# Issuing k's projection directly behind q's in a two-layer attention kernel

### Which function is being tuned?

```python
def _attention(x, ctx, wq, wk, wv, wo, bo):      # 20 heads of 64, INNER = 1280
    q = (x @ wq).reshape(B, N, HEADS, DHEAD).transpose(0, 2, 1, 3)
    k = (ctx @ wk).reshape(B, M, HEADS, DHEAD).transpose(0, 2, 1, 3)
    v = (ctx @ wv).reshape(B, M, HEADS, DHEAD).transpose(0, 2, 1, 3)
    sim = jnp.einsum('bhid,bhjd->bhij', q, k) * SCALE
    attn = jax.nn.softmax(sim, axis=-1)
    out = jnp.einsum('bhij,bhjd->bhid', attn, v)
    return out.transpose(0, 2, 1, 3).reshape(B, N, INNER) @ wo + bo
...
n = _layer_norm(x, ln1_g, ln1_b)                 # x: 32 x 128 x 160
x = x + _attention(n, n, a1_wq, a1_wk, a1_wv, a1_wo, a1_bo)
n = _layer_norm(x, ln2_g, ln2_b)
x = x + _attention(n, context, a2_wq, a2_wk, a2_wv, a2_wo, a2_bo)   # context: 32 x 128 x 256
x = _geglu_ff(_layer_norm(x, ln3_g, ln3_b), ff_w1, ff_b1, ff_w2, ff_b2) + x
# then a second cross-attention, 20 heads of 8, over tokens 0-76 and 77-127 of the context
```

### What was edited?

On TensorE, k's projection is issued directly after q's, and head 0's transposes come after k instead of between the two. On VectorE, k's copy is correspondingly put ahead of the copy of head 0's transposes. No instruction is added or removed.

```diff
@@ TensorE, step s of layer a
                     if s < PAIRS and (a, s) != (0, 0):
                         into_a(A_AT["q", a, s], f"q{a + 1}", slice(s * P, (s + 1) * P), norm=1 if (a, s) == (1, 0) else None)
-                    if LAG_T <= s < PAIRS + LAG_T:
-                        p_transposes(a, s - LAG_T, 0)
                     if s < PAIRS and (a, s) != (0, 0) and (a == 0 or s >= K_AHEAD):
                         keys(a, s)
                     if a == 0 and PAIRS <= s < PAIRS + K_AHEAD:
                         keys(1, s - PAIRS)
+                    if LAG_T <= s < PAIRS + LAG_T:
+                        p_transposes(a, s - LAG_T, 0)
@@ VectorE, step s of layer a
+                    if s < PAIRS and (a, s) != (0, 0) and (a == 0 or s >= K_AHEAD):
+                        k_copy(a, s)
+                    if a == 0 and PAIRS <= s < PAIRS + K_AHEAD:
+                        k_copy(1, s - PAIRS)
                     if (a, s - LAG_T, 0) in T_BY_DVE:
                         t_copy(a, s - LAG_T, 0)
-                    if s < PAIRS and (a, s) != (0, 0) and (a == 0 or s >= K_AHEAD):
-                        k_copy(a, s)
                     if a == 0 and s - 1 in SPLIT_LATER:
                         split_chunks(s - 1)
-                    if a == 0 and PAIRS <= s < PAIRS + K_AHEAD:
-                        k_copy(1, s - PAIRS)
```

### Where does the old version spend its time?

One profiled execution on the slowest core, in us unless ns is written; L12 is line 12 of the kernel. 1 busy time (PEld: TensorE's weight loads), 2 busy tenths in 40 slices (PEclk: granted clock), 3 DMA queues, 4 the chain that ended last, 5 costly groups with the idle time before them and its releaser, 6 DMA issues.

```text
span 271.2 us, 5522 instructions; the slowest of 8 cores (266.2 to 271.2 us)
## 1 busy us (share of the span) xinstructions
PE 248.5 (92%) x1994; PEld 205.3 (76%) x1994; DVE 154.2 (57%) x349; ACT 144.1 (53%) x486; POOL 126.9 (47%) x140
## 2 busy tenths in 40 slices
PE   1679769999999989989999999999989998899994
PEld 1557548788888878768888888897868987677763
DVE  1852376755555775725545544454293339699863
ACT  1625542766664552347855555545244357676770
POOL 2364090777770886402733553433272793873000
PEclk9979959999999999999999999999997999999999
DMA  5689964532330000300100000000000000000000
GB/s 120 199 199 238 262 175 116 182 85 87 85 88 0 0 2 0 109 2 1 37 2 0 2 0 2 1 2 0 2 15 1 2 0 0 2 0 15 4 16 24
DMA packets 11146, 14.11 MB, mean 52 GB/s; under 512 B 1008, under 2 KB 7920, under 8 KB 11120
## 3 DMA queue, kind: packets, MB, share of 16 engines
q1 hardware_dynamic: 11120, 13.76, 18.7%
HBM read 13.43 MB, written 0.33 MB: 51 GB/s over the span
## 4 chain that ended last, share of the span: by engine, by line
PE 73%; DVE 11%; DMA 6%; SPq 3%; issue 3%; POOL 2%; ACT 1%; DVEq 0%; POOLq 0%
PE pA L656 14%; PE pB L656 13%; PE pS L656 13%; PE pY L656 12%; PE pO L656 9%; PE pT_ L733 6%; DMA staging<-in_k_rest 4%; DMA row<-in_rows 2%; PE pY L964 1%; DVE prob L1042 1%; PE pT_ L964 1%; DVE nmx L1195 1%; PE pS L800 1%; SPq L327 1%; DVE q_lo L1011 1%
## 5 line engine op out<-in xcount | busy, mean ns | idle before, releaser
L523 ACT ACTIVATE prob<-pS,nmx 128x128 f32<-128x128 f32 x160 | 56.5, 379 | 30.6 <-DVE nmx L1080 30.6
L386 POOL TENSOR_TENSOR prob<-prob,rden 128x512 f32<-128x512 f32 x40 | 40.7, 1038 | 62.1 <-DVE rden L1089 61.9
L1080 DVE TENSOR_REDUCE nmx<-pS 128x4 f32<-128x512 f32 x40 | 25.8, 685 | 29.0 <-PE pS L656 28.9
L656 PE MATMUL pS<-kT,qT 64*128 64x128 f32 x320 | 35.0, 285 | 0.0
L523 ACT ACTIVATION_READ_ACCUMULATOR prob<-pS,nmx 128x1 f32 x160 | 34.9, 218 | 0.0
L514 ACT ACTIVATE pT<-pT_ 128x512 f32<-128x512 f32 x29 | 17.6, 607 | 31.8 <-PE pT_ L733 31.8
L656 PEld LDWEIGHTS pS<-kT,qT 64*128 64x128 f32 x320 | 30.9, 187 | 4.4 <-issue 3.6
L733 PE MATMUL pT_<-ident,prob 128*128 128x128 f32 x160 | 24.4, 275 | 0.4 <-POOL prob L386 0.3
L1074 DVE COPY kT<-pB 128x512 f32<-128x512 f32 x20 | 13.8, 688 | 18.3 <-PE pB L656 18.3
L656 PE MATMUL pO<-pT,V 128*64 128x128 f32 x320 | 21.9, 279 | 0.7 <-ACT pT L514 0.7
L733 PEld LDWEIGHTS pT_<-ident,prob 128*128 128x128 f32 x160 | 19.3, 141 | 4.0 <-POOL prob L386 1.2
(11 more groups left out here) (242 smaller groups left out, 565.2 us busy)
## 6 DMA issues: line engine op xcount, KB each, us to landing
staging<-in_k SPq DMA_DIRECT2D x5, 320.0 KB, 8.9
staging<-in_v SPq DMA_DIRECT2D x4, 320.0 KB, 3.2
staging<-in_q SPq DMA_DIRECT2D x3, 320.0 KB, 2.8
strA<-in_wo SPq DMA_DIRECT2D x1, 800.0 KB, 12.5
strB<-in_wo SPq DMA_DIRECT2D x1, 800.0 KB, 6.9
staging<-in_q_rest SPq DMA_DIRECT2D x3, 240.0 KB, 2.7
row<-in_rows SPq DMA_DIRECT2D x1, 640.0 KB, 6.9
staging<-in_w SPq DMA_DIRECT2D x2, 320.0 KB, 2.9
```

The lines of the kernel that those rows point to most:

```text
L386: pool.tensor_tensor(v, v, rden[:, u % 2, hh, :].unsqueeze(2).broadcast_to([P, B, N]), ALU.mult).then_inc(norm_done, 1)
L523: last = nc.scalar.activation(prob[:, u % 2, hh, b * N:(b + 1) * N], pS[hh][:, b * N:(b + 1) * N], ACT.Exp, bias=nmx[:, u % 2, hh, b:b + 1 ...
L656: return nc.tensor.matmul(out, l, r, start=start, stop=stop, skip_group_check=True)
L1080: nc.vector.tensor_reduce(nmx[:, u % 2, hh, :], pS[hh][:, :].rearrange("p (b n) -> p b n", b=B), AX.X, ALU.max, negate=True).then_inc(m_do ...
```

### How fast was the old version?

| what | value |
|---|---|
| time, median of 2 runs | 274.65 us (273.36 to 275.95) |
| the profiled execution: time, span | 273.29 us, 271.2 us |
| PE busy, share of the span | 248.5 us, 92% |
| DVE, ACT, POOL busy | 57%, 53%, 47% |
| PE in the window 130 to 150 us (layer two) | 20.00 of 20.00 us |
| PE in the window 30 to 50 us (layer one's start) | 15.94 of 20.00 us, granted clock 0.83 |
| ACT copies pT<-pT_ (L514) | x29, mean 607 ns; idle before them 31.8 us |
| DVE copies kT<-pB (L1074) | x20, mean 688 ns; idle before them 18.3 us |

### What did the forecast say?

TensorE was taken to bound the kernel, with work only reordered. Layer two's steady units (+1.1), its first unit (+1.2) and layer one net (+0.2) sum to +2.5 us, giving 277.0 us, range 274.4 to 279.2.

### Did it help?

Change in run time: +0.90%.

The changed kernel takes 276.45 us (median of 43 runs) against 273.96 us (42 runs) for the kernel before: ratio 1.0090, 95% interval 1.0075 to 1.0104, slower by 2.5 us.

A forecast was written before the change was run, and what follows sets the result against it.

The forecast's parts named there:

- the first step with transposes in layer two: Layer two's first unit with transposes: no output product between, head 1 at about 131.8 instead of 130.54, +1.2 us.
- the six steady units of layer two: Layer two: VectorE copies k before head 0, so head 1's transposes start 0.15 to 0.2 us later, about +1.1 in six units.
- the first step with transposes in layer one: Layer one's first unit with transposes: ScalarE's copy puts head 1 at 44.5 instead of 43.63, +0.9 us.
- the later units of layer one: Layer one: six later units and a 0.3 us wait for GpSimd give back about 0.7 of the 0.9 us.
- The rival, 273.6 us: Head 0's copy returns in time in every steady unit, only the two first units stall, 1.3 us come in full.
- a saved start-up: TensorE, k right behind q: start-up of about 0.09 us paid once per unit, not twice, in 14 units, at most 1.3 us.

### Why was the prediction right?

The forecast was 277.0 us (+2.4 against 274.65), within 2%, range 274.4 to 279.2; measured were 276.45 us and a ratio of 1.0090 (1.0075 to 1.0104), which is +2.5 us.

The main cause: the kernel works on pairs of heads (a unit, one a step, ten a layer), and both heads' transposes use one PSUM bank in turn, so head 1's wait until head 0's result has been copied out. k's projection used to fill this time. Moved ahead of head 0, it no longer does, and in layer two VectorE moreover copies k first. From q of layer one's first step with transposes to the last head-1 transposes of layer two, called the stretch here, this made 153.24 us out of 150.56 (median of the eight cores). With head 0 put back between q and k in the first such step of each layer, and head 0's copy put back ahead of k's, the kernel took 274.26 us against 274.96 us for the kernel before (ratio 0.9985, 0.9964 to 1.0006), and 150.17 us for the stretch: the whole loss was gone, although k still stood directly behind q in the other steps.

Point by point:

- Forecast: the first step with transposes in layer two loses 1.2 us, as there is no output product to cover the copy. Right: +1.18 us, of which the profile names 1.03 as a wait of TensorE for VectorE's copy.
- Forecast: the six steady units of layer two lose 1.1 us, as k's copy stands ahead of head 0's. Right in the mechanism, a little too large: 0.14 us a unit, 0.86 in all. Copying head 0 first again, with TensorE's order as changed, brought this part back (from layer two's first head 1 to its last 61.22 us, against 62.10 changed and 61.21 before), and the time to 275.60 us, ratio 1.0032 (1.0006 to 1.0058).
- Forecast: the first step with transposes in layer one loses 0.9 us. It lost 1.01, of which the profile names 0.78 as a wait for ScalarE's copy.
- Forecast: the later units of layer one give back about 0.7 us, by 0.09 us in each of six, since the start-up of a projection behind transposes is paid once and not twice, and by a wait for GpSimd of 0.3 us that ends (these two make 0.84, so the 0.7 was already rounded down). This is the step that failed: only 0.31 us came back. The wait did end, and the step that had it became 0.42 us shorter (median of the cores 7.25 to 6.83), a little more than the forecast 0.3. The five units behind it gave back nothing: a steady one took 6.70 us in both kernels, and the two steps at the layer's end that project layer two's first k, which the forecast left out, became longer by 0.04 us each. The start-up itself is saved: the first two matmuls of k lie 0.24 us apart (62.72 and 62.96) instead of 0.32 (62.16 and 62.48). But head 0's transposes are now followed by the output product, whose first matmul comes 0.43 us after the transposes start (63.66 to 64.09), where k's came after 0.36 (61.80 to 62.16). What the one successor of the transposes saves, the other pays. The Trainium skill, "TensorE: Matmul & The Clock Gate", section "Back-to-back issue gap", says that the spacing of matmuls is set by the weight load and the matmul together. The trace is in line with it: the output product's weight load starts at 63.99 us, 0.10 us ahead of its matmul, where k's stood at 62.13, 0.03 us ahead of its own.
- The rival, 273.6 us, was that the copy of head 0 comes back before the output product is through in every steady unit and a saved start-up gives 1.3 us. It held in one half: in layer one the copy did come back in time. Its gain did not exist: with the first steps and VectorE's order put back as above, and k directly behind q in all other steps, nothing waited for head 0's copy, and from layer two's first head 1 to its last it took 61.21 us, as in the kernel before.

The terms of the forecast add up to +2.5 us, and their errors cancelled in part, which is luck: in the stretch the loss was 2.7 us, with 0.2 too much forecast for the steady units of layer two and 0.5 too little for layer one. With the change in layer one alone the kernel took 275.12 us, ratio 1.0005 (0.9979 to 1.0030), and 0.6 us more in that stretch than the kernel before; with the first such step of each layer put back alone it took 275.56 us, ratio 1.0020 (0.9995 to 1.0045), and 1.6 us less there than the changed kernel.

What stays open: the small gain of 0.4 us in the stretch, with the first steps and VectorE's order put back, stands in the traces but is too small for the times to confirm. Whether the change in layer one costs the whole kernel time isn't settled by the times either; the stretch says 0.6 to 0.7 us. And with head 0's copy alone put back ahead of k's, the times (ratio 1.0032, at most 1.0058) came out lower than the stretch would have them (1.62 us more than before, 1.0059).

### What carries over to other kernels?

Where two pieces of work share one buffer, the work issued between them is what hides the copy: count it before moving it, and count it in the first and last steps of a pipeline on their own, where one of the stages in between is missing. When an instruction moves on one engine, look at which copies the other engine now makes first; a copy that releases the critical engine goes ahead of one that is needed a step later. A start-up cost saved between two pieces of work may be paid again by the pair that the move creates.

### What did the runs show that was not expected?

TensorE can lose time without showing idle time. The six steady units of layer two took 42.94 us before and 43.80 us changed, and in both the profile calls TensorE busy throughout (42.94 of 42.94 us, 43.80 of 43.80): the rows of overlapping matmuls take up the short waits. The Trainium skill, "Perfetto Trace Analysis", section "Identifying the Most-Contended Engine", says that matmul busy time is a poor measure of how near TensorE is to its limit; the trace agrees. The page's totals, 248.5 and 251.9 us for the same 1994 matmuls, are a worse measure still, since they belong to two different cores. Of these 3.4 us only 1.2 lie in the stretch; the other 2.2 lie ahead of it (28.18 and 30.42 us), where TensorE's busy time differs by 2.6 us among the cores of the kernel before (26.3 to 28.9, at granted clocks of 0.86 to 0.96) and by 3.7 among those of the changed one.

The cores of one run differ by far more than the change: in the kernel before, q of layer one's step 3 starts between 37.19 and 41.77 us, and the spans lie between 266.2 and 271.2 us; changed, it starts between 36.31 and 41.99 us. From that row to layer two's last head 1, however, six of eight cores before lie between 150.48 and 150.73 us; the other two, with 151.35 and 151.69, began it at a low granted clock (0.78 and 0.73 in the first 4 to 5 us).

From there to the end each core of each kernel takes either 77.9 to 78.0 or 79.3 to 79.5 us, and the granted clock tells the two apart. In the 20 us behind layer two's last head 1 it was 1.00 on all 32 cores with the short end and 0.91 on all 16 with the long one, in the six kernels traced. On the slowest core of the kernel before it was 0.51 from 204.50 to 207.50 us, and the rows show what that costs, as the same matmul stands there at the low and at the full clock:

```profile
203.81 0.38 PE L656 MATMUL pA<-n_lo,q_hi 128*128 128x256 f32 x1 [1.26 <-DVE n_lo L1054]
...
207.40 0.41 PE L656 MATMUL pA<-n_lo,q_hi 128*128 128x256 f32 x1
...
209.15 0.28 PE L656 MATMUL pA<-n_lo,q_hi 128*128 128x256 f32 x1
```

About 3 us at 1.2 instead of 2.4 GHz cost 1.5 us, which is the difference between the two ends. TensorE had stood still for 1.26 us shortly before the clock fell; but a core whose clock stayed up had the same 1.26 us, so what chooses the cores stays open. Compared stretch by stretch, 0.1 us a unit can be read from a trace whose whole span can't show it.
